# Slots of a hybrid attention kernel re-ordered: first score sum of layer a, GpSimd's products and scales, values products and gate

**Profiler page.** The page is one execution under the profiler, slowest core; times in us unless marked ns, Lnnn a source line. Parts: engine busy times, 40 slices in busy tenths (PEclk is TensorE's granted clock), DMA queues, the critical chain, the costliest instruction groups (busy, mean ns, idle before and its releaser), DMA issues.

```text
span 1210.7 us, 21089 instructions
## 1 busy us (share of the span) xinstructions
PE 1112.8 (92%) x6568; PEld 783.7 (65%) x6568; DVE 856.8 (71%) x1663; ACT 848.5 (70%) x2002; POOL 445.4 (37%) x280
## 2 busy tenths in 40 slices
PE   3258999898999989899999999999999999999998
PEld 1145567575766757566776777677677767767675
DVE  7898886969779696986656666665666657565543
ACT  4056776767678677767868786886868688686774
POOL 7754955838386593840212112021211202121100
PEclk8579999999999999999999999999999999999999
DMA  4013232233233133233323332332343233234340
GB/s 122 0 44 82 49 88 69 62 87 80 57 80 84 46 87 87 52 79 87 74 58 87 87 72 58 95 82 56 87 95 81 51 93 87 54 85 96 88 96 10
DMA packets 56597, 88.85 MB, mean 73 GB/s; under 512 B 8552, under 2 KB 15216, under 8 KB 56560
## 3 DMA queue, kind: packets, MB, share of 16 engines
q1 hardware_dynamic: 56560, 88.38, 31.0%
HBM read 3.68 MB, written 2.10 MB: 5 GB/s over the span
## 4 chain that ended last, share of the span: by engine, by line
PE 70%; DVE 18%; issue 5%; ACT 4%; POOL 1%; DVEq 0%; DMA 0%; ACTq 0%; POOLq 0%
PE heads_out L1441 15%; PE turned L1426 14%; PE scores L1418 8%; PE scores L1419 7%; PE side L1454 4%; DVE neg_max L1008 4%; DVE a_s L1060 4%; PE misc L1369 3%; PE misc L1371 3%; PE misc L1370 3%; PE side L1477 3%; DVE s_o L1094 3%; ACT probs L764 2%; PE misc L1396 1%; PE side L1465 1%
## 5 line engine op out<-in xcount | busy, mean ns | idle before, releaser
L1008 DVE TENSOR_REDUCE neg_max<-scores 128x1 f32<-128x512 f32 x512 | 343.8, 680 | 139.3 <-PE scores L1419 139.2
L764 ACT ACTIVATE probs<-scores,neg_max 128x512 f32<-128x512 f32 x512 | 356.4, 696 | 69.5 <-DVE neg_max L1008 68.1
L770 ACT ACTIVATE probs_t<-turned 128x512 f32<-128x512 f32 x512 | 308.3, 602 | 93.3 <-PE turned L1426 90.9
L1426 PE MATMUL turned<-ident,probs 128*128 128x128 f32 x2048 | 312.6, 275 | 23.6 <-ACT probs L764 22.3
L1426 PEld LDWEIGHTS turned<-ident,probs 128*128 128x128 f32 x2048 | 247.9, 141 | 93.7 <-ACT probs L764 45.9
L624 POOL TENSOR_TENSOR scale_w<-gate,recip 128x512 f32<-128x512 f32 x63 | 65.9, 1046 | 543.5 <-DVE recip L1013 426.4
L1418 PE MATMUL scores<-k_lo,q_rows 128*128 128x512 f32 x512 | 259.1, 506 | 6.0 <-DVE k_lo L975 5.1
L1441 PE MATMUL heads_out<-probs_t,v_sb 128*64 128x512 f32 x1008 | 230.2, 598 | 0.0
L1419 PE MATMUL scores<-k_twice,q_rows 128*128 128x512 f32 x512 | 203.5, 398 | 0.0
L1441 PEld LDWEIGHTS heads_out<-probs_t,v_sb 128*64 128x64 f32 x1008 | 66.8, 136 | 117.8 <-issue 116.0
L1418 PEld LDWEIGHTS scores<-k_lo,q_rows 128*128 128x128 f32 x512 | 97.8, 191 | 68.5 <-issue 55.4
(11 more groups left out here) (194 smaller groups left out, 1524.7 us busy)
## 6 DMA issues: line engine op xcount, KB each, us to landing
q_rows<-q_hi SPq DMA_DIRECT2D x126, 256.0 KB, 3.7
k_twice<-k_hi SPq DMA_DIRECT2D x252, 128.0 KB, 2.8
q_rows<-q_lo SPq DMA_DIRECT2D x126, 128.0 KB, 3.7
out_dram<-x_all SPq DMA_DIRECT2D x7, 256.0 KB, 2.5
x_all<-in_L_attn_a_x_dram SPq DMA_DIRECT2D x2, 256.0 KB, 3.2
probs_t<-in_L_ffn_Wkv_dram SPq DMA_DIRECT2D x1, 512.0 KB
probs_t<-in_L_ffn_Wq_dram SPq DMA_DIRECT2D x1, 256.0 KB
wo<-in_L_ffn_Wo_dram SPq DMA_DIRECT2D x1, 256.0 KB
```

Source lines behind the costliest of these rows:

```text
L764: nc.scalar.activation(probs[:, u % 4, :], scores[u % 3][:, :], ACT.Exp, bias=neg_max[:, u:u + 1], accum_out=row_sum[:, u:u + 1]).then_inc ...
L770: nc.scalar.activation(probs_t[:, h % 4, :, t * P:(t + 1) * P], turned[u % 2][:, :].rearrange("p (c q) -> p c q", c=NT), ACT.Copy)\
L1008: nc.vector.tensor_reduce(neg_max[:, u:u + 1], scores[u % 3][:, :], AX.X, ALU.max, negate=True)\
L1426: last = nc.tensor.transpose(tile_of(turned[u % 2], c), probs[:, u % 4, c * P:(c + 1) * P], ident[:, :])
```

**Timings so far.**

- time, median of 3 runs: 1212.85 us (1212.69 to 1212.91)
- profiled execution: 1212.49 us, span 1210.7 us
- TensorE matmul busy: 1112.8 us (92%)
- VectorE busy: 856.8 us (71%)
- ScalarE busy: 848.5 us (70%)
- GpSimd busy: 445.4 us (37%)
- chain that ended last: PE 70%, DVE 18%, issue 5%, ACT 4%
- mean granted TensorE clock: 0.976 of full speed

**Task.**

```python
def attn_a(x):                      # 16 heads of 8, every row by itself
    Q, K, V = x @ Wq.T, x @ Wk.T, x @ Wv.T
    scores = einsum('bshd,bstd->bsht', Q, K) / sqrt(8)
    return einsum('bsht,bstd->bshd', softmax(scores), V) @ Wfc.T
def ffn(x):                         # 8 heads of 64 over 512 rows
    s = sigmoid(x @ Ws); keep the top 3 of 8 heads in s, others 0
    attn = softmax(q * 64**-0.5 @ k.T)
    return einsum('bhte,bth->bte', (attn @ v) @ Wo + bo, s)
x = x + attn_a(layernorm(x))
x = x + ffn(layernorm(x))
x = x + attn_b(layernorm(x))        # linear attention, buckets of 64 rows
x = x + ffn(layernorm(x))           # the same weights again
```

**Change tried.** Only the tables of slots are changed; every instruction stays. In layer a's head the projection of tile 0 stays in slot 17, the first half sum of its scores goes from slot 21 to 19 and the second from 22 to 21, and the last projection goes from slot 23 to 25. On GpSimd the last scale of a period (`3-`) comes after the first values product, and the third scale (`2`) after all four score products. The first values sums move by a slot, the gate's two parts go from slots 3 and 9 to 1 and 10, and norms, reciprocals, the output projection and the second half of layer 1's work in the first period (`REST_`) move too.

```diff
--- before.py
+++ after.py
@@ -241,38 +241,38 @@
         PAIR = 2 * NT
         LAST = PERIODS - 1
         PAIR_ROWS = 8 * 16
-        MISC_SLOTS = {0: "q1", 2: "k1", 4: "scale3-", 5: "v0", 6: "v1", 7: "v2", 8: "v3", 9: "q2", 11: "k2", 13: "scale0", 15: "q3", 17: "k3", 18: "gate_t", 19: "scale1", 20: "xt+", 23: "logits+", 24: "q0+", 26: "k0+", 28: "scale2"}
-        PV_SLOTS = {3: ("3-", (0, 1, 2, 3)), 13: ("0", (0, 1, 2, 3)), 19: ("1", (0, 1, 2, 3)), 26: ("2", (0, 1, 2, 3))}
-        RECIP_SLOTS = {0: "3-", 7: "0", 17: "1", 22: "2"}
-        OUT_SLOTS = {6: "3-", 17: "0", 19: "1", 30: "2"}
-        WO_SLOTS = {13: (0,), 14: (1, 2), 15: (3,)}
+        MISC_SLOTS = {0: "q1", 2: "k1", 4: "scale3-", 5: "v0", 6: "v1", 7: "v2", 8: "v3", 9: "q2", 11: "k2", 13: "scale0", 14: "q3", 17: "k3", 18: "gate_t", 19: "scale1", 20: "xt+", 23: "logits+", 24: "q0+", 26: "k0+", 29: "scale2"}
+        PV_SLOTS = {3: ("3-", (0, 1, 2, 3)), 13: ("0", (0, 1, 2, 3)), 20: ("1", (0, 1, 2, 3)), 27: ("2", (0, 1, 2, 3))}
+        RECIP_SLOTS = {0: "3-", 9: "0", 14: "1", 25: "2"}
+        OUT_SLOTS = {5: "3-", 17: "0", 20: "1", 30: "2"}
+        WO_SLOTS = {13: (0, 1), 15: (2, 3)}
         WO_ADD = 15
-        GATE_SLOTS = (3, 9)
-        NORM_SLOT, XN_SLOT = (13, 16)
-
-
-        A_NORM, A_XN, A_XT, A_QKV = 13, 13, 16, (17, 18, 21, 23)
-        A_SCORES = (21, 22, 23, 24, 25, 26, 27, 28)
-        A_VALUES = (30, 31, 33, 35, 36, 37, 38, 39)
-        A_SOFTMAX, A_EXP, A_SUMS, A_RECIP = (24, 29), (26, 29), (31, 34), 36
+        GATE_SLOTS = (1, 10)
+        NORM_SLOT, XN_SLOT = (12, 18)
+
+
+        A_NORM, A_XN, A_XT, A_QKV = 13, 13, 16, (17, 19, 21, 25)
+        A_SCORES = (19, 21, 22, 23, 25, 26, 27, 28)
+        A_VALUES = (31, 32, 34, 35, 36, 37, 38, 39)
+        A_SOFTMAX, A_EXP, A_SUMS, A_RECIP = (25, 29), (27, 33), (31, 34), 37
         A_NORMALISE, A_OT, A_FC, A_ADD = 40, 41, 43, 43
 
-        B_NORM, B_XN, B_XT, B_QKV = 13, 13, 16, (17, 18, 20, 23)
+        B_NORM, B_XN, B_XT, B_QKV = 13, 14, 16, (17, 18, 20, 24)
         B_MAX, B_EXP, B_SOFTMAX, B_QT = 25, 25, 25, 29
-        B_CTX, B_SUM, B_ATT, B_OUT = (31, 32, 36), (31, 34, 35), (37, 39), (38, 39)
+        B_CTX, B_SUM, B_ATT, B_OUT = (31, 34, 36), (31, 34, 36), (38, 39), (38, 39)
         B_OT, B_FC, B_ADD = 41, 43, 43
 
 
-        REST_SCORES, REST_SOFTMAX, REST_EXP = {2: 33, 3: 35}, {1: 36}, {0: 32, 1: 36}
-        REST_VALUES, REST_SUMS, REST_RECIP, REST_NORMALISE = (38, 39, 40, 41), (36, 40), 40, 42
-        REST_OT, REST_FC, REST_ADD = 43, 44, 44
-
-
-        G_SCALE = {1: "3-", 11: "0", 17: "1", 23: "2"}
-        G_MARKS, G_F_RSTD = 4, 12
-        G_SIDE_RSTD, G_SCORES, G_VALUES = 12, (18, 22, 22, 23), (24, 29, 34, 34)
-        G_REST_VALUES = (32, 36, 36, 39)
-        G_MASKS = (34, 34, 35, 37, 39, 39, 39)
+        REST_SCORES, REST_SOFTMAX, REST_EXP = {2: 32, 3: 33}, {1: 33}, {0: 32, 1: 34}
+        REST_VALUES, REST_SUMS, REST_RECIP, REST_NORMALISE = (33, 35, 37, 40), (35, 37), 38, 41
+        REST_OT, REST_FC, REST_ADD = 41, 43, 43
+
+
+        G_SCALE = {5: "3-", 13: "0", 21: "1", 27: "2"}
+        G_MARKS, G_F_RSTD = 12, 17
+        G_SIDE_RSTD, G_SCORES, G_VALUES = 14, (21, 25, 26, 26), (34, 40, 40, 40)
+        G_REST_VALUES = (33, 33, 40, 43)
+        G_MASKS = (40, 40, 40, 40, 41, 41, 43)
 
         def runs(phase, task):
```

**Predicted.** VectorE was taken to bound a 38.22 us stretch of each layer-a period. Up to 1.2 us gained, less waits of 0.5 and 0.2 to 0.5, was put at about 0.45 x 6 = 2.7 us: 1210.2 us, range 1204 to 1217.

**After the run.** New time over old: 1.0666, so slower.

The changed kernel takes 1293.08 us (median of four runs, 1291.77 to 1294.91) against 1212.77 us of the kernel before (also the median of four runs), a ratio of 1.0666 with a 95% interval of 1.0648 to 1.0685: 80 us slower.

What follows compares the result with a forecast made beforehand.

Steps and rivals of the forecast that it cites:

- worst case: Both GpSimd chains hold VectorE in its stretch: 2.2 us lost against 1.2 gained, six layers lose 6 us, 1219 us.
- slack of more than a slot: Gate, norms, reciprocals and the other moved tasks were said to have this much room, so their moves cost nothing.
- way to a slower kernel: Late projection and late scale each hold VectorE by 1 us and more; slower by over 0.2% had chance 0.22.
- only layer a's periods can change much: Layer b periods have matmuls busy 69.79 of 70.21 us; layer a periods lose about 4.5 us to VectorE.
- gain of the moved half sum: A 1.20 us half sum of scores moves from VectorE's stretch into idle time at slot 19: up to 1.2 us a layer.
- the two new waits: VectorE waits for the last projection, two slots later, 0.5 us, and around the late scale `3-`, 0.2 to 0.5 us.
- the other moved tasks and the first period's changes: Put at nothing: the tasks have slack, and VectorE's work in the first period is the same.

**Why the prediction was wrong.**

The prediction was 1210.2 us, in a range of 1204 to 1217, with 1219 us for its worst case; the time was 1293.08 us.

**Main cause.** The changed order puts four kinds of VectorE instructions of the layer-a periods beside GpSimd's products of 4.5 us, and each is held until the product ends. Their busy time grew by 98.4 us (normalisation 24.8, layer a's subtraction 33.4, the gate's addition 17.1 and its comparison 23.1), and TensorE soon waited for VectorE: in one such period it was without a matmul for 14.3 us instead of 4.5, and ran its matmuls at a granted clock of 0.96 instead of 1.00. With the normalisation alone moved off the product the kernel took 1268.26 us; with the subtraction alone left out and a reduction of one input in its place, 1266.55 us; with the gate's operands alone in PSUM, in their place, 1253.44 us. That gave back 24.8, 26.5 and 39.6 us, where these groups had grown by 24.8, 33.4 and 40.2 us. With all three it took 1198.93 us, below the 1212.5 us of the kernel before in the same comparison. The whole loss is thus shown to be holding.

**The step that failed** was the sentence that the gate, the norms and the other moved tasks have slack of more than a slot, together with taking every VectorE duration from the trace as fixed. Their slack was counted in waits; what they ran beside was not looked at. The normalisation went from slot 16, ahead of the first product, to slot 18, where the product starts: 5.25 us instead of 1.11 us for its four instructions. The gate went from slot 3, near the end of a values product, to slot 1, where two products now run back to back: its addition and its comparison were held by one each. Layer a's subtraction hardly moved (one half by a slot, the other not at all), but GpSimd's products moved under it: in the kernel before, a half started at 281.81 us, 0.33 us ahead of a product, and took 0.93 us; in the kernel after it started 0.29 us behind one and took 4.79 us. The forecast's way to a slower kernel, two longer GpSimd chains that VectorE waits for, was not what cost the time: with the four groups no longer held, the waits behind the two chains were 0.68 and 0.65 us.

**The signs were in the trace of the kernel before.** Within its first 81 us the same four normalisation instructions took 5.17 us beside a GpSimd product, against 1.11 us in later periods, and the gate's addition took 3.02 us beside one, against 0.17 us in the periods with layer b (lines of GpSimd's and of VectorE's timeline, by time):

```profile
49.70 4.46 POOL L483 TENSOR_TENSOR a_prod<-probs_t 128x2048 f32<-128x2048 f32 x1
...
49.84 5.17 DVE L942 TENSOR_SCALAR f_xn<-x_all,f_mv,f_rstd 128x128 f32<-128x128 f32 x4 [1.19 <-POOL f_rstd L612]
...
75.67 4.54 POOL L490 TENSOR_TENSOR a_prod<-a_p,probs_t 128x2048 f32<-128x2048 f32 x1 [11.24 <-DVE a_s L1060]
...
77.23 3.02 DVE L982 TENSOR_SCALAR g_den<-g_exp 128x32 f32<-128x32 f32 x1
```

The normalisation ends at 55.01 us and its product at 54.16, the addition at 80.25 and its product at 80.21. Weaker signs: of the two halves of layer a's subtraction in one later period, of the same shape, one took 0.93 us and one 0.75 us, and a GpSimd product of 4.55 us took 5.03 us where it started beside that subtraction; with the subtraction replaced, in the same order, it took 4.56 to 4.58 us.

**What the held instructions have in common.** Held were instructions with two inputs from SBUF (subtraction, comparison) and `tensor_scalar` from SBUF to SBUF (normalisation, addition); reductions were not. The Trainium skill, "SBUF — State Buffer", section "Who interferes with whom", states that VectorE and GpSimd share one port pair as a lock held for a whole instruction, that a VectorE instruction with two SBUF inputs contends with a GpSimd instruction that reads SBUF, and that `tensor_scalar` can do so in its 2-port mode while `tensor_reduce` on this chip does not. The times here agree on each, though no run shows the ports or the mode: the subtraction took 3.63 us on average with two SBUF inputs but 0.69 us with its maximum in PSUM, beside a product too, the addition 1.56 us from SBUF to SBUF but 0.18 us into PSUM, and the half sums stayed at 1.2 us. The question that was missing is what GpSimd does at the moment of every moved VectorE task.

**That only layer a's periods can change much**, and that no order gains in those with layer b, was nearly right: the periods with layer b went from 70.2 to 69.9 us.

**The gain of the moved half sum**, put at up to 1.2 us a layer inside idle time, and **the two new waits**, put at 0.5 us and 0.2 to 0.5 us, were about right as a mechanism. With the four groups no longer held, the early sum waited 3.28 us where TensorE bounds the stretch, and the two waits were 0.68 and 0.65 us. A layer-a period then took 71.0 us, against 71.3 us for the order before with the same operand edits and the gate's first part at slot 1: 0.3 us of gain by the whole order, where 0.45 us was forecast. The half sum alone was not put back. The forecast's own terms, 1.2 less 0.5 less 0.2 to 0.5, give 0.2 to 0.5 us and not 0.2 to 0.6, so about 2.1 us for six layers and not 2.7; this slip is far too small to matter here.

**That the other moved tasks and the first period's changes are worth nothing** was wrong too, in the other direction. With the holding removed, the changed order took 1198.93 us and the order before, with the gate's first part at slot 1, 1208.82 us: 9.9 us. By their profiles (spans of 1196.4 and 1205.0 us, 8.6 us apart) 2.4 us lie ahead of the second period's first scale (167.06 against 169.48 us), about 1.4 us in the six layer-a periods behind it, 2.7 us in the periods with layer b and 2.1 us at the end. Which of the moved slots brings these was not tried.

**What to carry to other kernels.**

When tasks of VectorE or GpSimd change their place, semaphores are half of the picture: list the VectorE instructions that read two SBUF tensors or are `tensor_scalar` from SBUF to SBUF, and look what GpSimd runs beside each in the new order. A long GpSimd instruction costs such a neighbour all of its rest, and the profile books it as busy time, so compare the mean time of one instruction between two runs before looking for waits. Where the order can't be helped, an operand in PSUM or a form with one input takes the instruction out of the conflict, if the PSUM bank does not bring a new wait: with the gate two slots later, such a bank cost 67 us here, 1276.15 against 1208.82. A task that keeps its slot is to be checked too, as the GpSimd instruction can move onto it.

**What the runs showed of the hardware.**

- An addition on 128 x 32 elements took 2.95 us beside a GpSimd product, and 0.18 us with its output in PSUM beside such a product: the price follows what is left of the neighbour, not the size of one's own work. Two subtractions of the same shape took 4.79 and 2.48 us beside products with 4.25 and 1.94 us left.
- The reciprocal between two held instructions took 0.35 us, and the reductions over SBUF 1.21 us, beside products as well as away from them.
- The hold goes both ways: a 1.05 us scale of GpSimd took 1.49 us in the changed kernel where VectorE's held subtraction ran next to it.
